# Attention weights split inside the rounds, from one raw buffer, with output products on other steps

### Which function is being tuned?

```python
# x [4, 1024, 512], 16 heads of 128, latent of 128
h = layernorm(x)
q = rope(rmsnorm(h @ wq))                   # per head, first 64 columns rotated
latent = h @ w_kv_down
k = rmsnorm(concat(rope(latent @ w_k_rope), latent @ w_k_nope))
v = latent @ wv
x = x + (softmax(causal(q @ k.T / sqrt(128))) @ v) @ wo
...
x = x + routed_experts(rmsnorm(x)) + shared_expert(rmsnorm(x))
```

### Which lines change?

The first phase now loads only the V and O columns, in four buffers, and stores the product V*O unsplit; the q and k weights are not touched by it. Inside a round, four pieces are loaded one after another into one raw buffer and split by ScalarE (high) and VectorE (low): the halves of V*O at the ends of steps 5 and 7, the first half of the q and k columns at step 15 and the second at step 0 of the next round. Three output products move to other steps. The addition of an output product that shares its step with a value product is made in that same step; the others are made in the next step as before. The sums of squares move ahead within VectorE's step.

```diff
-    WIDE = WQK + WV + WO
+    WIDE = WV + WO
+    SETS = 4
...
+            def copy_product(p):
+                s = p % SETS
+                act.wait_ge(vo_filled, p + 1)
+                if p >= SETS:
+                    act.wait_ge(stored[s], 16 * (p // SETS))
+                nc.scalar.activation(vo[:, s], vo_ps[:, s], ACT.Copy).then_inc(vo_copied, 1)
...
-    OUT_AT = {8: 0, 10: 1, 12: 2, 14: 3, 15: 4, 16: 5, 18: 6, 19: 7}
+    OUT_AT = {8: 0, 10: 1, 12: 2, 13: 3, 14: 4, 16: 5, 18: 6, 20: 7}
...
-    LAST_STEP = 20
+    LAST_STEP = 21
+    QK_PART = WQK // 2
+    PIECES_AT = {0: "qk1", 5: "vo0", 7: "vo1", 15: "qk0"}
...
+    def added_at_once(kind, u):
+
+        return outputs_at(kind, u) if values_at(kind, u) else []
+
+    def added_after(kind, u):
+
+        return outputs_at(kind, u - 1) if u > 0 and not values_at(kind, u - 1) else []
...
+        raw = sb("at_raw", [P, QK_PART], F32)
...
+            def load_piece(name, r):
+                part = int(name[-1])
+                if piece(name, r) > 0:
+                    sp.wait_ge(raw_split, piece(name, r))
+                p = r % PAIRS
+                if name[:2] == "qk":
+                    sp.dma_start(raw[:], attn_w[p:p + 1, :, part * QK_PART:(part + 1) * QK_PART]
+                                 .rearrange("o p n -> (o p) n")).then_inc(raw_loaded, 16)
+                else:
+                    sp.dma_start(raw[:, 0:D], vo_dram[p:p + 1, :, part * D:(part + 1) * D]
+                                 .rearrange("o p n -> (o p) n")).then_inc(raw_loaded, 16)
...
# ScalarE, behind the exponential of its step
+                    for name, R in pieces_at(kind, r, u):
+                        n = piece(name, R)
+                        act.wait_ge(raw_loaded, 16 * n + 16)
+                        if name == "vo0" and follows(kind):
+                            act.wait_ge(sum_filled, sum0 + sum_at[kind]["out", -1, TB - 1] + 1)
+                        dst, src = part_of(name, wqk_hi, wvo_hi)
+                        high(dst, src, raw_high)
...
# VectorE, behind the maximum of its step
+                    for d, t in added_at_once(kind, u):
+                        add_output(d, t)
+                    for i in projections(kind, u - 1) if u > 0 else []:
+                        n = TB * (r + 1) + i
+                        dve.wait_ge(squared, n + 1)
+                        nc.vector.tensor_reduce(sums[:, i, :], squares[:], AXIS_X, ALU.add).then_inc(summed, 1)
...
# VectorE, at the end of its step
+                    for name, R in pieces_at(kind, r, u):
+                        n = piece(name, R)
+                        dve.wait_ge(raw_high, n + 1)
+                        dst, src = part_of(name, wqk_lo, wvo_lo)
+                        low(dst, src, part_of(name, wqk_hi, wvo_hi)[0], raw_split)
...
# TensorE, before the first projection and the first output product of a round
-                            pe.wait_ge(wqk_loaded, 32 * (r + 1) + 32)
+                            pe.wait_ge(raw_split, piece("qk1", r + 1) + 1)
...
-                            pe.wait_ge(wvo_loaded, 32 * r + 32)
+                            pe.wait_ge(raw_split, piece("vo1", r) + 1)
```

More of the change, by code:

```diff
@@ L54, in wait_apart, with prepare_weights @@
     eng.tensor_tensor(scratch[:, column:column + 1], scratch[:, 0:1], scratch[:, 0:1], ALU.add)
-def prepare_weights(nc, attn_w, w_hi_dram, w_lo_dram):
-    WIDE = WQK + WV + WO
+def prepare_weights(nc, attn_w, vo_dram):
+    WIDE = WV + WO
+    SETS = 4
     with ExitStack() as ctx:
@@ L66, in sem @@
             return ctx.enter_context(nc.semaphore(name))
[L68 to L78, removed]
+        raw = sb("pw_raw", [P, SETS, WIDE], F32)
+        hi = sb("pw_hi", [P, SETS, WIDE], F32R)
+        lo = sb("pw_lo", [P, SETS, WIDE], F32R)
+        vo = sb("pw_vo", [P, SETS, 2, D], F32)
+        vo_ps = ctx.enter_context(nc.psum_tensor("pw_vo_ps", [P, SETS, 2, BANK], F32))
+        loaded = [sem(f"pw_loaded{s}") for s in range(SETS)]
+        stored = [sem(f"pw_stored{s}") for s in range(SETS)]
+        hi_done, lo_done, vo_filled, vo_copied = (
+            sem("pw_hi_done"), sem("pw_lo_done"), sem("pw_vo_filled"), sem("pw_vo_copied"))
         def wv_of(x, s, h):
-            return x[:, s, WQK + h * DL:WQK + (h + 1) * DL]
+            return x[:, s, h * DL:(h + 1) * DL]
         def wo_of(x, s, h):
-            return x[:, s, WQK + WV + h * D:WQK + WV + (h + 1) * D]
+            return x[:, s, WV + h * D:WV + (h + 1) * D]
         block = ctx.enter_context(nc.Block())
@@ L89, in _ @@
         def _(sp):
[L90 to L94, removed]
+            for p in range(PAIRS):
+                s = p % SETS
+                if p >= SETS:
+                    sp.wait_ge(lo_done, p - SETS + 1)
+                sp.dma_start(raw[:, s, :], attn_w[p:p + 1, :, WQK:].rearrange("o p n -> (o p) n")) \
+                  .then_inc(loaded[s], 16)
@@ L106, in _ @@
+            for p in range(PAIRS):
+                s = p % SETS
+                act.wait_ge(loaded[s], 16 * (p // SETS) + 16)
+                if p >= SETS:
+                    act.wait_ge(vo_filled, p - SETS + 1)
+                nc.scalar.activation(hi[:, s, :], raw[:, s, :], ACT.Copy).then_inc(hi_done, 1)
+                if p >= 1:
+                    copy_product(p - 1)
+            copy_product(PAIRS - 1)
         @block.vector
         def _(dve):
[L108 to L115, removed]
+            for p in range(PAIRS):
+                s = p % SETS
+                dve.wait_ge(hi_done, p + 1)
+                nc.vector.tensor_tensor(lo[:, s, :], raw[:, s, :], hi[:, s, :], ALU.subtract).then_inc(lo_done, 1)
@@ L117, in _ @@
         @block.tensor
         def _(pe):
[L119 to L125, removed]
+            for p in range(PAIRS):
+                s = p % SETS
+                pe.wait_ge(lo_done, p + 1)
+                if p >= SETS:
+                    pe.wait_ge(vo_copied, p - SETS + 1)
+                for h in range(2):
+                    mm3(nc.tensor, vo_ps[:, s, h, :], (wv_of(hi, s, h), wv_of(lo, s, h)),
+                        (wo_of(hi, s, h), wo_of(lo, s, h)), signal=vo_filled if h == 1 else None)
@@ L127, in _ @@
         @block.gpsimd
         def _(pool):
[L129 to L139, removed]
@@ L140, in _ @@
-            for s in range(2):
-                pool.wait_ge(stored[s], STORES * (PAIRS // 2))
-def attention(nc, x, w_kv_down, q_norm_rows, k_norm_col, cos, sin, w_hi_dram, w_lo_dram, x2_dram):
+            for p in range(PAIRS):
+                s = p % SETS
+                pool.wait_ge(vo_copied, p + 1)
+                pool.dma_start(vo_dram[p:p + 1].rearrange("o p n -> (o p) n"),
+                               vo[:, s].rearrange("p h n -> p (h n)")).then_inc(stored[s], 16)
+            for s in range(SETS):
+                pool.wait_ge(stored[s], 16 * (PAIRS // SETS))
@@ L149, in attention @@
+def attention(nc, x, w_kv_down, q_norm_rows, k_norm_col, cos, sin, attn_w, vo_dram, x2_dram):
     STEPS = 2 * TB
@@ L283, in sum_base, with piece, pieces_at @@
         return 0 if kind == "first" else FIRST_SUMS - SUMS + SUMS * r
+    def piece(name, r):
+        if name == "qk0":
+            return (0, 2)[r] if isinstance(r, int) and r < 2 else 4 * r - 2
+        if name == "qk1":
+            return 1 if isinstance(r, int) and r < 1 else 4 * r - 1
+        last = 1 if isinstance(r, int) and r == ROUNDS - 1 else 0
+        return 4 * r + (4 if name == "vo0" else 5) - last
+    def pieces_at(kind, r, u):
+        if kind == "before" and u == 0:
+            return [("qk0", 0), ("qk1", 0)]
+        name = PIECES_AT.get(u)
+        if name is None or kind == "after" or (kind == "before" and name[:2] == "vo"):
+            return []
+        if name[:2] == "qk" and not heads_next(kind):
+            return []
+        return [(name, r + {"qk0": 2, "qk1": 1, "vo0": 0, "vo1": 0}[name])]
     def all_rounds(eng, body):
@@ L381, in attention @@
             sem("at_ln_stats"), sem("at_ln_aggr"), sem("at_ln_var_added"), sem("at_ln_rstd"), sem("at_xn_ready"))
-        wqk_loaded, wvo_loaded = sem("at_wqk_loaded"), sem("at_wvo_loaded")
+        raw_loaded, raw_high, raw_split = sem("at_raw_loaded"), sem("at_raw_high"), sem("at_raw_split")
         slot_filled, qk_filled, lat_filled, turn_filled, sum_filled = (
@@ L397, in wqk, with part_of @@
             return w[:, c * 2 * DK:(c + 1) * 2 * DK]
+        def part_of(name, w_qk, w_vo):
+            part = int(name[-1])
+            if name[:2] == "qk":
+                return w_qk[:, part * QK_PART:(part + 1) * QK_PART], raw[:]
+            return w_vo[:, part, :], raw[:, 0:D]
         block = ctx.enter_context(nc.Block())
@@ L427, in store_acc @@
                   .then_inc(x2_stored[half], 16)
[L429 to L451, removed]
+            def load_piece(name, r):
+                part = int(name[-1])
+                if piece(name, r) > 0:
+                    sp.wait_ge(raw_split, piece(name, r))
```

(50 more changed lines are left out.)

### What did one profiled run look like?

How to read it: one execution, slowest core, us unless ns; L and a number is a source line. 1 busy time by engine, 2 the same in 40 slices (tenths; PEclk the granted TensorE clock), 3 DMA queues, 4 the chain that set the end, 5 groups by cost and what they waited for, 6 DMA issues and landing times. The chain is left out here.

```text
span 4130.0 us, 71752 instructions
## 1 busy us (share of the span) xinstructions
PE 3454.0 (84%) x21254; PEld 2971.4 (72%) x21255; DVE 2672.9 (65%) x5924; ACT 1723.4 (42%) x3893; POOL 1499.8 (36%) x2695
## 2 busy tenths in 40 slices
PE   2698998888989889889889889833279999999998
PEld 1587887777878778778778778722167777777777
DVE  3676777777777777778777767766334444445566
ACT  3454554555555445445445445421133333332111
POOL 1322222222222222222223222126556556651554
PEclk8899999999999999999999999965589999999999
DMA  7200000211101110110120010059254454542665
GB/s 293 83 30 31 34 25 36 85 35 37 35 25 37 65 55 24 37 35 24 39 77 34 24 37 34 11 171 97 36 185 168 162 199 165 185 152 87 206 203 161
DMA packets 119830, 357.25 MB, mean 87 GB/s; under 512 B 16960, under 2 KB 17344, under 8 KB 114272
## 3 DMA queue, kind: packets, MB, share of 16 engines
q1 hardware_dynamic: 60064, 208.42, 16.6%
q0 software_dynamic: 31808, 94.60, 7.2%
q10 hardware_dynamic: 27648, 50.34, 3.2%
HBM read 258.34 MB, written 94.96 MB: 86 GB/s over the span
## 5 line engine op out<-in xcount | busy, mean ns | idle before, releaser
L593 ACT ACTIVATE at_probs<-at_slot,at_shift 128x128 f32<-128x128 f32 (+7 forms) x512 | 381.3, 745 | 618.6 <-DVE at_shift L664 616.9
L43 PE MATMUL at_sum_ps<-at_pT_hi,at_lat_hi 128*128 128x256 f32 (+1 forms) x1280 | 372.0, 291 | 118.3 <-DVE at_acc L641 118.3
L606 DVE TENSOR_TENSOR at_pT_lo<-at_turn,at_pT_hi 128x512 fp32r<-128x512 f32 (+3 forms) x768 | 402.5, 550 | 88.8 <-ACT at_pT_hi L536 83.9
L739 PE MATMUL at_turn<-at_ident,at_probs 128*128 128x128 f32 x2304 | 367.2, 282 | 62.0 <-DVE at_probs L631 25.6
L512 POOL TENSOR_TENSOR at_sums_eps<-at_sums,at_att_eps 128x4 f32<-128x4 f32 x256 | 53.5, 209 | 972.9 <-DVE at_sums L706 972.9
L521 POOL TENSOR_TENSOR at_turned<-at_qk,at_cos 128x128 f32<-128x128 f32 x256 | 119.1, 465 | 771.2 <-DVE at_qk L681 771.2
L606 DVE TENSOR_TENSOR at_oT_lo<-at_sum_ps,at_oT_hi 128x256 fp32r<-128x256 f32 x256 | 108.6, 424 | 447.9 <-ACT at_oT_hi L536 447.9
L664 DVE TENSOR_REDUCE at_shift<-at_slot 128x1 f32<-128x128 f32 (+7 forms) x512 | 384.1, 750 | 0.3 <-PE at_slot L764 0.3
L44 PE MATMUL at_sum_ps<-at_pT_lo,at_lat_hi 128*128 128x256 f32 (+1 forms) x1280 | 381.7, 298 | 0.0
L536 ACT ACTIVATE at_pT_hi<-at_turn 128x512 fp32r<-128x512 f32 (+3 forms) x768 | 349.7, 489 | 72.0 <-PE at_turn L739 63.2
L45 PE MATMUL at_sum_ps<-at_pT_hi,at_lat_lo 128*128 128x256 f32 (+1 forms) x1280 | 379.6, 297 | 0.0
(11 more groups left out here) (269 smaller groups left out, 10384.5 us busy)
## 6 DMA issues: line engine op xcount, KB each, us to landing
ex_w_raw<-in_w SPq DMA_DIRECT2D x32, 1536.0 KB, 7.9
scratch_y<-ex_y ACTq DMA_DIRECT2D x160, 256.0 KB
at_wqk_hi<-scratch_w_hi SPq DMA_DIRECT2D x32, 640.0 KB, 3.9
at_wqk_lo<-scratch_w_lo SPq DMA_DIRECT2D x32, 640.0 KB, 5.1
at_wvo_hi<-scratch_w_hi SPq DMA_DIRECT2D x32, 512.0 KB, 3.6
at_wvo_lo<-scratch_w_lo SPq DMA_DIRECT2D x32, 512.0 KB, 4.5
pw_raw<-in_attn_w SPq DMA_DIRECT2D x8, 1280.0 KB, 7.9
at_x_in<-in_x SPq DMA_DIRECT2D x17, 512.0 KB, 3.6
```

The source lines that it names most:

```text
L43: pe.matmul(out, a, b, start=start, stop=False)
L593: nc.scalar.activation(probs[:, s % 2, 0:width], slot[:, s % 2, 0:width], ACT.Exp, bias=shift[:, s % 2:s % 2 + 1], accum_out=row_sum[:, s ...
L606: return nc.vector.tensor_tensor(dst, src, high, ALU.subtract).then_inc(signal, 1)
L739: last = nc.tensor.transpose(turn[:, w % 2, k - blocks[0], :], probs[:, s % 2, k * P:(k + 1) * P], ident[:])
```

### What were the times without the change?

| what | before |
|---|---|
| time, median of 3 runs | 4138.6 us (4124.33 to 4140.3) |
| the profiled execution: its time, its span | 4131.58 us, 4130.0 us |
| TensorE (PE) busy | 3454.0 us, 84% |
| VectorE (DVE) busy | 2672.9 us, 65% |
| ScalarE (ACT) busy | 1723.4 us, 42% |
| GpSimd (POOL) busy | 1499.8 us, 36% |
| stretch 0 to 98 us, the first phase: PE, DVE, ACT busy | 23.40, 32.40, 31.58 us |
| stretch 600 to 2400 us, inside attention: PE, DVE, ACT busy | 1590.54, 1354.40, 909.56 us |
| additions of an output product to at_acc in that stretch | 180, median 682 ns |
| mean granted clock of TensorE in these two stretches, as a share of full speed | 0.82, 0.97 |

### What was predicted before the run?

It took TensorE as the engine with the work in the attention rounds, 1590.5 of 1800 us busy. Sum: 4138 - 155 - 30 - 50 + 32 + 80 = 4015 us; it said 4020, from 3935 to 4090.

### Did it help?

New time over old: 0.9724, so faster.

The changed kernel takes 4016.73 us (median; 4012.41 to 4026.42) against 4132.15 us of the kernel before in the same comparison: a ratio of 0.9724, 95% interval 0.9694 to 0.9754.

The account below looks back on a forecast made before the run.

Parts of the forecast that it names:

- The wait for the addition: Attention rounds: TensorE's products into at_sum_ps wait for VectorE's addition to at_acc, 4.8 us a round, 155 us over 32 rounds.
- slow matmuls: At a round's end, matmuls behind the wait run at 0.41 instead of 0.28 us; 30 us in all to be saved.
- the one step where an output product and a value product still share the bank: Step 13 of each round: one addition of 0.68 us with its signals stays, 1 us a round, 32 us given back.
- The 5.16 us: Length read for TensorE's wait for the addition at a round's end, in the kernel before.
- nearly half of TensorE's idle time: Between 600 and 2400 us: the wait for the addition, 108.7 us in 42 waits, called nearly half of what TensorE leaves idle.
- The first phase: Before attention: ends near 48 instead of 98.06 us with half the columns, no second split and four buffers; 50 us saved.
- The splits: Weight splits taken over by the rounds: VectorE 2.5, ScalarE about 2.1 us a round; cost given as 2.5 a round, 80 us.
- the chain split, load, split: Between step 15 and step 1's projection: q, k halves share one raw buffer, so split, load and split take 6 to 7 us.
- most of that fits into slack: In the rounds: most of VectorE's and ScalarE's added split work fits into slack; only the q, k halves don't.
- The prediction's way to a slower kernel: ScalarE and VectorE stand at each half's load, the wait returns at 8 us a round, slow clock: 4165 us; slower 0.05.

### Why was the prediction right, and where it was not?

The main cause of the shorter time is that two costs were removed. TensorE's waits for the additions of output products fell from 153.9 to 9.0 us: with the new steps of the output products alone the rounds are 130 us shorter and the kernel takes 4006.17 us. And the first phase, which attention waits for, ends 63 us earlier; that is read from the traces, it was not changed alone. Against this, splitting the weights inside the rounds costs about 80 us: with all but 8 columns of each later split left out the rounds are 83 us shorter and the kernel takes 3935.22 us. The sum, 130 + 57 - 80 = 107, comes near the 114 us between the spans, of which 5 lie in unchanged code behind attention.

- The end result was predicted as 4020 us and measured as 4016.73 us. The terms were right in kind, with some errors that cancel, so that a distance of 3 us is partly luck.
- The wait for the addition. Predicted: 155 us of waits and 30 us of slow matmuls go, and the one step where an output product and a value product still share the bank gives 32 back, net 153. Measured: the wait fell by 145 us (153.9 to 9.0) and the busy time by 31 us. The shared step costs next to nothing, since only 9.0 us of waits for any addition are left. What the sum lacked is the next wait in line: with the output products' steps changed alone, 78 us came back, 43 in the wait for GpSimd's rotated heads (53.7 to 96.8) and 35 at the turns of the loop over the rounds, in waits that the profile doesn't attribute. So this term is 130 us, not 153. The 5.16 us that the prediction reads at a round's end is one of 10 longer waits, at the turn of the loop; the sum went by the total of all waits, so it doesn't suffer. That the wait was nearly half of TensorE's idle time is a slip: 108.7 of 209.5 us is a little more.
- The first phase. Predicted 50 us, without a working for the new length; measured 63 (60 in four other kernels with the same first phase), less 6 lost at the start of attention: 57 us. There ScalarE waits 11.9 us for the first pieces to land; that this makes up the 6 us was not tried.
- The splits. Predicted 80 us; measured 83 by narrowing them and 78 as the difference between the whole change and the output products alone. The size was right. The step behind it was half right. It put all of the cost on the chain split, load, split of the q and k halves at a round's end. These halves do cost most, by difference 59 of 83 us, and the chain shown below lasts 6.7 us, from 1036.46 to 1043.12, where 6 to 7 had been worked out. But TensorE's wait for the end of that chain fell by only 26 us with narrow splits (39.0 to 13.0); the rest of the 59 us shows as other waits and slower matmuls. And the step "most of that fits into slack" failed for the V*O halves, which cost some 24 us. In VectorE's list they do fit, since TensorE waits for no V*O half. Nearly all of the 24 us come through GpSimd, which the prediction left out: a V*O split holds up the rotation of q and k beside it, and TensorE's wait for the rotated heads is 65.3 us with these splits and 43.6 with them cut to 8 columns (last section).
- The prediction's way to a slower kernel was that ScalarE and VectorE would stand at the loads. They don't: ScalarE waits for them 1.2 us in all 32 rounds. What TensorE waits for is VectorE's part: with only its low parts narrow, 70 of the 83 us are back.

The changed kernel's timeline around one round's end: ScalarE's and VectorE's pieces, the load between them, and the projection that waits.

```profile
1036.46 0.73 ACT L567 ACTIVATE at_wqk_hi<-at_raw 128x640 fp32r<-128x640 f32 x1
...
1037.43 0.82 DVE L644 TENSOR_TENSOR at_wqk_lo<-at_raw,at_wqk_hi 128x640 fp32r<-128x640 f32 x1
...
1038.28 0.33 SPq L466 DMA_DIRECT2D at_raw<-in_attn_w  x1
...
1041.23 0.74 ACT L567 ACTIVATE at_wqk_hi<-at_raw 128x640 fp32r<-128x640 f32 x1
...
1042.00 1.12 DVE L644 TENSOR_TENSOR at_wqk_lo<-at_raw,at_wqk_hi 128x640 fp32r<-128x640 f32 x1
...
1043.26 0.51 PE L43 MATMUL at_qk_ps<-at_wqk_hi,at_xT_hi 128*128 128x256 f32 x1 [1.82 <-DVE at_wqk_lo L644]
```

ScalarE's wait for those loads in all rounds (us, times, longest):

```profile
ACT at_wqk_hi L567 <- DMA at_raw<-in_attn_w: 1.2, 6, 0.2
```

The load of 2.9 us ends just when ScalarE is through with its other work, so it shows in no wait, and yet it is in the chain. A narrower split shortens the same chain.

- Two parts of the change are not additive. The splits cost 125 us in the rounds with the old places of the output products and of the sums of squares (the kernel then takes 4207.08 us, slower than before) and about 80 with the new ones. In the old order the split of the first q and k half stands directly ahead of an addition on which TensorE waits, and that wait grew from 153.9 to 176.9 us. The splits also raise TensorE's busy time more there, by 41 us against 18. These two, 23 us each, are as large as the difference of 45, but neither was tried by itself.
- The sums of squares, which the prediction left out, also moved. They put 57 us into the wait for the low part of a turned key (13.4 to 70.8), which looked like a cost to undo. With the sums moved back that wait fell to 16.4 us, the wait for GpSimd grew from 65.3 to 98.6, and the ratio went from 0.9724 to 0.9699, with overlapping intervals. TensorE's "issue" waits (6.6 us before, 21.1 after, 41.5 with the output products' steps alone) stand at the turns of the loop over two rounds, 153 us apart in the changed kernel where two turns follow each other; what the engine does in them stays open.

### What carries over to other kernels?

When a wait of the busiest engine is removed, price the next wait in line before counting the whole: here 143 us of one wait and 44 us of busy time went, and the rounds were 130 us shorter. A row that shows a wait should be held against its siblings: the 5.16 us were one of 10 at the loop's turn, the others at a round's end lasted 2.8 to 2.9. Work that is moved from an idle phase into a loop costs by the engine list it stands in and by which later instruction of that list another engine waits for; take the work away but leave its loads and signals, and the trace tells its price (83 us) and its owner (VectorE, 70). And a wait that grew with a change is no cost until undoing it shortens the time.

### What did the runs show of the hardware that was not expected?

VectorE's splits slow GpSimd, and GpSimd slows them. A low part of a q and k half has both inputs in SBUF and takes 0.82 us as a rule (median 818 ns), but 1.0 to 1.1 us in 11 of 65, each time with a GpSimd operation already running. A rotation takes 0.46 us, and about 1.0 where such a split runs. The changed kernel's timeline at the place above, GpSimd:

```profile
1041.99 0.46 POOL L552 TENSOR_TENSOR at_turned<-at_qk,at_cos 128x128 f32<-128x128 f32 x1 [1.06 <-DVE at_qk L726]
1042.40 1.04 POOL L552 TENSOR_TENSOR at_turned<-at_qk,at_sin 128x128 f32<-128x128 f32 x1
```

The groups of the rotation in the changed kernel, and with narrow splits (busy us, mean ns):

```profile
L552 POOL TENSOR_TENSOR at_turned<-at_qk,at_cos 128x128 f32<-128x128 f32 x256 | 143.1, 559 | 817.5 <-DVE at_qk L726 817.5
```

```profile
L552 POOL TENSOR_TENSOR at_turned<-at_qk,at_cos 128x128 f32<-128x128 f32 x256 | 119.7, 467 | 811.8 <-DVE at_qk L727 811.8
```

The second rotation ends at 1043.44, 0.32 us after the split's end at 1043.12, as if it had been held for the whole of it. The mean falls from 559 to 467 ns with the splits narrow. The Trainium skill, SBUF — State Buffer, section "SBUF: two separate sides", says that a VectorE operation with two SBUF inputs and a GpSimd operation that reads SBUF take one port pair in turns, and that the later one is held until the other is through. This trace agrees: 1.12 for 0.82 us on VectorE, 1.04 for 0.46 on GpSimd. The split was held for 0.30 of the 0.45 us that the rotation still ran.

What this costs TensorE lies behind the V*O splits. One of them, and a later operation of the rotation, which takes 0.32 us as a rule (median 322 ns):

```profile
1070.70 0.89 DVE L644 TENSOR_TENSOR at_wvo_lo<-at_raw,at_wvo_hi 128x512 fp32r<-128x512 f32 x1 [0.62 <-ACT at_wvo_hi L567]
...
1071.12 0.65 POOL L557 TENSOR_TENSOR at_qk<-at_turned 128x64 f32<-128x64 f32 x1
```

TensorE then stands 0.55 us for these heads. With only the V*O splits narrow its wait for rotated heads falls from 65.3 to 43.6 us, and GpSimd's busy time in the rounds falls by 24 us (730.61 to 706.47). The fall is at the heads whose rotation runs next to a V*O split (39.8 to 18.5 us); at all others the wait stays (25.5 and 25.1). The q and k splits hold the rotation too, but with all splits narrow that wait is 43.6 us as well. No run changed this sharing by itself.
